# Layer norm, state-space scan and top-k router on eight cores: phase one of later tiles spread over more slots, the prologue reordered, the carry copied three pairs back

**Profile.** One profiled execution on the slowest core, in us unless ns is written; L12 is line 12 of the kernel. 1 busy time (PEld: TensorE's weight loads), 2 busy tenths in 40 slices (PEclk: granted clock), 3 DMA queues, 4 the chain that ended last, 5 costly groups with the idle time before them and its releaser, 6 DMA issues.

```text
span 1704.2 us, 50497 instructions; the slowest of 8 cores (1692.5 to 1704.2 us)
## 1 busy us (share of the span) xinstructions
PE 1400.4 (82%) x18576; PEld 972.4 (57%) x18576; DVE 1418.7 (83%) x1441; ACT 1087.7 (64%) x2346; POOL 1368.2 (80%) x651
## 2 busy tenths in 40 slices
PE   1356888888887888889898788988888788888897
PEld 1244656565665656656565565655656566666664
DVE  3338798989888979898978879898988899999897
ACT  2355757575758757676666775757576855555553
POOL 1005888888878969798888888888887899999998
PEclk9677999999999999999999999999999999999999
DMA  9434322222234221313132322222021411111110
GB/s 286 105 83 134 112 84 60 78 58 82 58 91 125 54 86 45 101 33 107 32 101 68 105 56 84 58 82 64 27 57 36 131 39 39 39 41 41 35 42 17
DMA packets 124036, 126.89 MB, mean 74 GB/s; under 512 B 75346, under 2 KB 108754, under 8 KB 121554
## 3 DMA queue, kind: packets, MB, share of 16 engines
q1 hardware_dynamic: 123794, 123.66, 25.9%
HBM read 89.80 MB, written 33.82 MB: 73 GB/s over the span
## 4 chain that ended last, share of the span: by engine, by line
PE 35%; DVE 20%; issue 17%; ACT 13%; POOL 8%; DMA 4%; SPq 1%; DVEq 1%; ACTq 0%; POOLq 0%
DVE ring L813 16%; PE be L459 14%; PE acc L488 11%; ACT ring L676 7%; POOL ring L897 5%; DMA xns<-stg 3%; PE scr L388 3%; PE fpj L408 3%; ACT bd L637 2%; DVE bns L755 2%; POOL us L884 2%; DVE f L820 2%; PE acc L480 2%; PE scr L437 1%; ACT xt_sb L554 1%
## 5 line engine op out<-in xcount | busy, mean ns | idle before, releaser
L813 DVE TENSOR_TENSOR_SCAN ring<-ring,hst,be 128x512 f32<-128x512 f32 x1024 | 1237.8, 1262 | 186.5 <-PE be L459 114.7
L897 POOL TENSOR_TENSOR ring<-ring,crep 128x1024 f32<-128x1024 f32 x512 | 1204.5, 2367 | 204.1 <-DVE ring L813 201.8
L676 ACT ACTIVATE ring<-dts,a_neg 128x512 f32<-128x512 f32 x1024 | 674.3, 709 | 57.9 <-DVE ring L813 57.7
L459 PE MATMUL be<-bd,uts 64*128 64x128 f32 x8192 | 615.0, 291 | 66.6 <-DVE ring L813 63.3
L459 PEld LDWEIGHTS be<-bd,uts 64*128 64x128 f32 x8192 | 518.4, 193 | 225.0 <-issue 224.2
L488 PE MATMUL acc<-ring,idf 64*64 64x256 f32 x8192 | 571.7, 395 | 9.5 <-POOL ring L897 9.5
L488 PEld LDWEIGHTS acc<-ring,idf 64*64 64x64 f32 x8192 | 277.0, 135 | 141.9 <-issue 23.8
L661 ACT ACTIVATE hst<-ring 128x2 f32<-128x2 f32 x384 | 76.9, 200 | 235.1 <-DVE ring L813 230.8
L884 POOL TENSOR_TENSOR us<-dts,xnt 128x512 f32<-128x512 f32 x64 | 81.3, 1270 | 80.9 <-ACT dts L649 78.0
L408 PE MATMUL fpj<-wcat,xn 128*128 128x224 bf16 x512 | 77.1, 277 | 50.8 <-ACT stg L572 30.3
L567 ACT ACTIVATE xn<-scr 128x512 bf16<-128x512 f32 x96 | 57.3, 597 | 87.3 <-PE fpj L408 71.8
(11 more groups left out here) (79 smaller groups left out, 528.4 us busy)
## 6 DMA issues: line engine op xcount, KB each, us to landing
xt_sb<-x SPq DMA_DIRECT2D x14, 2048.0 KB, 8.6
xns<-stg SPq DMA_DIRECT2D x128, 128.0 KB, 2.3
xnt<-xns SPq DMA_DIRECT2D x64, 256.0 KB, 3.4
crep<-bcs SPq DMA_DIRECT2D x32, 512.0 KB, 4.7
xnp<-xns SPq DMA_DIRECT2D x128, 128.0 KB, 3.1
out<-f SPq DMA_DIRECT2D x128, 128.0 KB, 2.5
ring<-wcat SPq DMA_DIRECT2D x4, 896.0 KB, 16.9
bd<-x SPq DMA_DIRECT2D x1, 2048.0 KB, 32.1
```

Source lines behind the costliest of these rows:

```text
L459: mi = T.matmul(be[q & 1][:, h * 512 + c * 128 : h * 512 + (c + 1) * 128], half(uts, g & 1)[h * 64 : h * 64 + 64, c * 128 : (c + 1) * 128] ...
L676: A.activation(half(aE[q % 3], i), half(dts, g & 1), AF.Exp, bias=0.0, scale=a_neg[:, n : n + 1]).then_inc(a_ex, 1)
L813: V.tensor_tensor_scan(half(hE[q % 3], i), half(aE[q % 3], i), be[q & 1].rearrange("p (t n) -> p n t", n=2)[:, i, :], hst[:, n : n + 1], O ...
L897: G.tensor_tensor(hC[q % 5], hE[q % 3], crep[:, j * 1024 : (j + 1) * 1024], Op.mult).then_inc(g_c, 1)
```

**Timings so far.**

| | us |
|---|---|
| median of 3 runs | 1707.37 |
| lowest, highest | 1707.15, 1709.48 |
| the profiled execution | 1705.79 |
| its span, slowest core | 1704.2 |
| spans of the 8 cores | 1692.5 to 1704.2 |

**Reference program.**

```python
xn = _layernorm(x)                       # x: (4, 2048, 4096), over the channels
# state-space part
xp = einsum('bld,rd->blr', xn, x_proj_w) # 128 + 16 + 16 rows
dt = softplus(einsum('blr,dr->bld', xp[..., :128], dt_proj_w) + dt_proj_b)
B, C = xp[..., 128:144], xp[..., 144:160]
dA, dBx = exp(dt[..., None] * A), dt[..., None] * B[:, :, None, :] * xn[..., None]
h = dA_t * h + dBx_t                     # scan over 2048 time steps, 16 states a channel
y = einsum('bdn,bn->bd', h, C_t) + D * xn
# router part
scores = softmax(xn @ router_weight.T + router_bias)   # 64 experts
topk_w, topk_idx = top_k(scores, 8)
ffn = xn * topk_w.sum(-1) + w_dense @ expert_bias
out = x_in + y + ffn
```

**Modification.** Later tiles (beside the scan): the 8 groups of four transposes come in every second slot in place of every slot, and a group of four projection matmuls is cut into two slots of two; the four normalisations stand three slots apart in place of one; the steps behind them move to later slots, and a tile starts every 27 slots in place of 28. In the loop, ACT copies the carry of pair q-3 rather than q-2 in slot q, and POOL makes `us` of the next group one slot earlier. Prologue: small loads go first, later x tiles and the `dtw`/`eb` loads further back; statistics run two tiles ahead and normalisation alternates with the copies out of PSUM; all diagonal tiles of the first block are made by DVE, one instruction a pair in place of eight.

```diff
-FS = 28
-VDIAG = (0, 1, 2, 3, 5, 7)
+FS = 27
...
     def sync_program():
-        sp_x(0)
         SY.dma_start(a_neg[:, :], d_alog[:, :]).then_inc(l_set, 16)
...
+        sp_x(0)
         for i in range(4):
             SY.dma_start(ring[:, i * 1792 : (i + 1) * 1792],
                          d_wcat[:, i * 1792 : (i + 1) * 1792]).then_inc(l_w[i], 16)
-        for r in range(1, NTT):
-            sp_x(r)
-        SY.dma_start(crep[:, 0:DH], d_dtw[:, :]).then_inc(l_dw, 16)
-        SY.dma_start(crep[0:NE, DH : 2 * DH], d_eb[:, :]).then_inc(l_dw, 16)
+        sp_x(1)
+        sp_x(2)
         for r in range(NTT):
             for i in range(4):
                 sp_spill(r, i)
+            if r == 0:
+                sp_x(3)
             if r == 1:
+                SY.dma_start(crep[:, 0:DH], d_dtw[:, :]).then_inc(l_dw, 16)
+                SY.dma_start(crep[0:NE, DH : 2 * DH], d_eb[:, :]).then_inc(l_dw, 16)
+            if r == 2:
                 sp_x(NTT)
...
# tensor_program, main loop
             for r, ph in slots(q):
-                if 13 <= ph < 21:
-                    pe_tr(r, ph - 13)
-                if 15 <= ph < 23:
-                    pe_pj(r, ph - 15)
-                if ph == 24:
+                if 12 <= ph < 28 and ph % 2 == 0:
+                    pe_tr(r, ph // 2 - 6)
+                if 15 <= ph < 31:
+                    pe_pj(r, (ph - 15) // 2, (ph - 15) % 2)
+                if ph == 33:
                     pe_xt2(r)
-                if ph == 27:
+                if ph == 36:
                     pe_wt(r)
...
# act_exp
-        if q >= 2 and (q - 2) // NJ // NDC < NK - 1:
-            act_hst(q - 2)
         if q >= 3:
             A.wait_ge(v_sc, 2 * q - 4)
+            if (q - 3) // NJ // NDC < NK - 1:
+                act_hst(q - 3)
...
# scalar_program, prologue
         for r in range(NTT):
+            if r + 1 < NTT:
+                act_chain(r + 1)
             if r >= 1:
                 act_xp(r - 1)
-            act_ev(r, 0)
-            act_ev(r, 2)
+            for p in range(4):
+                act_ev(r, 2 * p)
+                if r + 1 < NTT:
+                    act_norm(r + 1, p)
+                if r >= 1 and p == 1:
+                    act_xt2(r - 1)
+                    act_sm(r - 1)
+                    act_mean(r - 1)
...
# scalar_program, main loop
-                if 10 <= ph < 14:
-                    act_norm(r, ph - 10)
-                if 15 <= ph < 23:
-                    act_ev(r, ph - 15)
-                if ph == 24:
+                if ph in (10, 13, 16, 19):
+                    act_norm(r, (ph - 10) // 3)
+                if 14 <= ph < 30 and ph % 2 == 0:
+                    act_ev(r, ph // 2 - 7)
+                if ph == 32:
                     act_xp(r)
-                if ph == 26:
+                if ph == 35:
                     act_xt2(r)
...
# dve_diag
-        for c in range(NTT):
-            for i in (0, 1):
-                vi = V.tensor_scalar(diag_of(j, c).rearrange("p (t n) -> p n t", n=2)[:, i, :], id64[:],
-                                     bnat[:, c * N + 2 * j + i : c * N + 2 * j + i + 1], None, Op.mult)
-        vi.then_inc(v_db, 1)
+        V.tensor_tensor(bd[:, j * 512 : (j + 1) * 512].rearrange("p (c t n) -> p c t n", c=NTT, n=2),
+                        id64[:].unsqueeze(1).unsqueeze(3).to_broadcast([128, NTT, 64, 2]),
+                        bnat[:, 0:64].rearrange("p (c n) -> p c n", c=NTT)[:, :, 2 * j : 2 * j + 2]
+                        .unsqueeze(2).to_broadcast([128, NTT, 64, 2]), Op.mult).then_inc(v_db, 1)
...
# vector_program, prologue
-        for m in range(8):
-            dve_bn(0, m)
+        for r in (0, 1):
+            for m in range(8):
+                dve_bn(r, m)
...
# gpsimd_program
-            if j == 3 and g + 1 < NG:
+            if j == 2 and g + 1 < NG:
                 pool_u(g + 1)
```

More of the change, by code:

```diff
@@ L53, in scratch_order @@
                 r, ph = (k + 1) * NTT + c, s - c * FS
-                if 13 <= ph < 21:
-                    add(("tr", r, ph - 13))
-                if ph == 24:
+                if 12 <= ph < 28 and ph % 2 == 0:
+                    add(("tr", r, ph // 2 - 6))
+                if ph == 33:
                     add(("xt2", r))
-                if ph == 27:
+                if ph == 36:
                     add(("wt", r))
@@ L350, in sync_program @@
             for r, ph in slots(q):
-                if 16 <= ph < 20:
-                    sp_spill(r, ph - 16)
+                if 16 <= ph < 24 and ph % 2 == 0:
+                    sp_spill(r, ph // 2 - 8)
                 if r == NTT and ph == 9:
                     sp_x(r + 1)
-                if ph == 22 and r + 2 < NK * NTT:
+                if ph == 28 and r + 2 < NK * NTT:
                     sp_x(r + 2)
-                if ph == 27:
+                if ph == 37:
                     sp_bc(r)
-                if ph == 30:
+                if ph == 40:
                     sp_wr(r)
-                if ph == 32 and r % NTT == NTT - 1:
+                if ph == 41 and r % NTT == NTT - 1:
                     sp_ws(r // NTT)
@@ L393, in pe_tr, with pe_pj @@
             ti.then_inc(p_scr, 1)
-    def pe_pj(r, i):
+    def pe_pj(r, i, part=None):
         if i == 0 and r >= 1:
@@ L405, in pe_pj @@
             T.wait_ge(a_scr, drained(("tr", r, i)))
-        for m in range(4):
+        for m in range(4) if part is None else (2 * part, 2 * part + 1):
             dc = 4 * i + m
@@ L409, in pe_pj @@
                           wc3[:, dc, :], start=(dc == 0), stop=False, skip_group_check=True)
-        if i == 7:
+        if i == 7 and part != 0:
             mi = T.matmul(fpj[:, 160:224], ones[:], rb_row[:], start=False, stop=True,
                           skip_group_check=True)
-        mi.then_inc(p_pj, 1)
+        if part != 0:
+            mi.then_inc(p_pj, 1)
     def pe_xt2(r):
@@ L449, in pe_b @@
             if k:
-                T.wait_ge(a_db, 2 + (k - 1) * NJ + j + 1)
-            elif j in VDIAG:
-                T.wait_ge(v_db, VDIAG.index(j) + 1)
+                T.wait_ge(a_db, (k - 1) * NJ + j + 1)
             else:
-                T.wait_ge(a_db, j // 2 - 1)
+                T.wait_ge(v_db, j + 1)
         if q >= 2:
@@ L630, in act_diag @@
     def act_diag(k, j):
-        if k:
-            A.wait_ge(p_b, (k * NDC - 1) * NJ + j + 1)
+        A.wait_ge(p_b, (k * NDC - 1) * NJ + j + 1)
         for c in range(NTT):
@@ L686, in scalar_program @@
         for r in range(NTT):
+            if r + 1 < NTT:
+                act_chain(r + 1)
             if r >= 1:
                 act_xp(r - 1)
-            act_ev(r, 0)
-            act_ev(r, 2)
-            if r >= 1:
[L692 to L708, removed]
+            for p in range(4):
[6 more added lines that the diff above has]
+                    act_mean(r - 1)
+            if r >= 1:
                 act_wt(r - 1)
@@ L716, in scalar_program @@
         act_ut(0)
-        A.wait_ge(a_xp, NTT)
         A.wait_ge(v_set, 2)
@@ L722, in scalar_program @@
             act_exp(q)
-            if q == 1:
-                act_diag(0, 4)
-                act_diag(0, 6)
             if j == 3 and g + 1 < NG:
@@ L744, in scalar_program @@
                     act_mean(r)
-                if ph == 29:
+                if ph == 38:
                     act_wt(r)
@@ L845, in vector_program @@
             dve_ev(r, 3)
-            for m in range(8):
-                if r and r + 1 < NTT:
-                    dve_bn(r + 1, m)
             if r >= 1:
@@ L852, in vector_program @@
             dve_ev(r, 7)
-            for m in range(8):
-                if r == 0:
-                    dve_bn(1, m)
+            if r + 2 < NTT:
+                for m in range(8):
+                    dve_bn(r + 2, m)
         dve_mx(NTT - 1)
@@ L859, in vector_program @@
         dve_w(NTT - 1)
-        for j in VDIAG[1:]:
+        for j in range(1, NJ):
             dve_diag(j)
```

**Effect.** Run time went down by 4.5%.

The changed kernel takes 1632.19 us (median of 4 runs, 1630.7 to 1634.28) beside 1708.42 us before (4 runs, 1707.15 to 1710.86): ratio 0.9554, 95% interval 0.9535 to 0.9572, or 76 us less. The profiled execution's span is 1630.9 us; the cores lie between 1624.4 and 1630.9 us, where they lay between 1692.5 and 1704.2 us.

The account below looks back on a forecast made before the run. POOL was taken to bound the last block, and other engines' bursts to set the pace in the three before. Gains of 39 (transposes), 13 (loosened waits) and 18 us (prologue) made 70 us, so 1637 us, range 1600 to 1678 us.

Parts of the forecast that it names:

- The floor: Last block, no phase one beside the scan: POOL bounds the kernel, and a slot takes at least 2.68 us.
- POOL's idle time in the three blocks: Three blocks before the last: POOL idles 10.2 of 60 us, so about 190 us at most to win.
- PE's burst: Slots with transposes: PE spaces them 3.09 us apart; halving its extra work brings each under 2.68 us, saving 39 us.
- Carry copy, earlier us and spread normalisations: Loop: these three changes loosen waits of ACT and PE, put at 13 us together as an estimate.
- Statistics keep their loss: Eight statistics slots a tile in the loop: they stay on DVE, so no gain was forecast there.
- The prologue, 8 us off the wait for the first store and 10 us off the rest: Before the loop: two loads fewer ahead of the first spill and early statistics save 18 us.
- The warned-of cost: Prologue: the first copies now wait for tile 1's statistics, set against the gain there; no separate size given.
- The way to a slower kernel: Loop: each of 16 slots stays at 3.09 us, losing 39 us more; about 1715 us, slower given 0.06.
- the two that it named: Overlapping neighbouring tiles: steps 33 and 36 were said to fall on the next tile's statistics; no separate size given.

**Why the prediction was right, and where its steps were off.**

1637 us was forecast and 1632 us measured. Prologue and loop each came near their terms (18 and 52 us forecast; 22.9 us, and 47.1 us with the last block, measured in the traces). Inside the loop the terms were not what happened, and that their sum came out is in part luck.

**The main cause.** The three blocks that carry a later tile's phase one went from 1212.8 to 1168.4 us, 44.4 of the 76 us. Two things did it together: a tile's transposes, projections, copies and stores no longer stand in successive slots close behind its normalisations, and ACT and POOL deliver earlier (the carry copied three pairs back, `us` made one slot earlier). The first alone is worth 11.4 us, the second alone nothing. It is the long slots that shrank most: slots of more than 4 us, mean of the cores, stood 103 us above the floor of 2.68 us before (42 slots) and stand 76 us above it now (36), 27 of the 44 us. The other part is the prologue: with it alone the kernel took 1682.67 us beside 1705.25 us, 1.35% less, and the loop was unchanged (1211.3 beside 1212.8 us).

**The floor.** POOL's 2.68 us a slot where no phase one runs beside the scan was right: the last block went only from 347.2 to 344.5 us, 2.69 us a slot. POOL's idle time in the three blocks, put at about 190 us from 10.2 of 60 us over 1190 us, comes to 202 us by that sum, and core 1 had 200; 154 are left.

**PE's burst, priced at 39 us (0.41 us in each of 8 slots of 12 tiles).** The place was right, and both numbers of the step were off. Two neighbouring slots 3.09 us apart stood for all; the mean over slots 13 to 22 of a tile (all cores, blocks 1 and 2) was 3.46 us, with slot 18 at 4.6 us in the mean of the tiles and at 6.7 us in the first. And the new slots did not fall under the floor: slots 12 to 26 average 2.90 us. The front as a whole, old against new with all else as changed, is worth 1212.9 - 1168.4 = 44.5 us. Moving the transposes and what hangs on them, still packed, from slots 13-20 to 20-27 gives 29.7 us of it, spreading the normalisations about 1 us, spreading transposes, projections and stores 13.7 us. And even of these 13.7 us, 11.3 lie in one slot a block, the last tile's slot 25, in which ACT waits for a store when they are packed (7.9 us, and 4.1 us when they are spread). So at the new place packing as such, the thing that the forecast priced, costs little; how much of the 29.7 us was PE's load at the old place is open.

**What was missed in it: the wait for the stores.** A few of the costliest slots were not PE's load. A load in SyncE's list waited for POOL, the store of the transposed tile stood behind it, and ACT waited for its buffer; 1.7 us at ACT grew into 4.6 us at DVE. TensorE's clock helped it grow: PE, held up behind ACT, was busy 0.59 of 3 us, was then granted 1.2 GHz (0.54 over the next 3 us), and its 16 matmuls for a slot took 2.02 us instead of 1.16. With the tile's front as before, all else as changed and four store buffers in place of two, no copy waited: the three blocks took 1194.0 instead of 1212.9 us, the slots of 7.2 us fell to 4.4, and the time that the three blocks ran at a granted 1.2 GHz fell from 95 to 72 us (mean of the cores; 76 us in the kernel before, 67 in the changed one). So some 19 us of what looks like PE's burst there is this chain, with the lower clock behind it. In the kernel before it was weaker: ACT of core 1 waited 5.8 us for the stores in the loop, where it waited 12.2 us in the kernel with the old front and the two small edits, so its price in the kernel before is not measured. In the changed kernel ACT does not wait for a store at all: the copies stand two slots apart.

**Carry copy, earlier us and spread normalisations, put at 13 us together as an estimate.** Mis-sized, and wrong as a separate term. Undone singly in the changed kernel, carry and us give back 14.6 and 15.2 us of loop; undone together 31.5 us. On the kernel before they give nothing (ratio 0.9982, 0.9963 to 1.0002): in the first tile of a block slot 13, where they help, gets shorter, 3.7 to 2.4 us, but slot 18, the one with the wait for the store, goes from 6.7 to 7.2 us and slot 26, with a later step, from 5.6 to 6.7 us. And the new slot layout without them is worth 11.4 us instead of 44.5. Layout and edits need each other: 11.4 us for one, 0 for the other, 44.4 us for both. The forecast's sum held, by luck, because the joint worth was near the two terms' sum, 52 us; one that had judged either alone by the same terms would have been far off.

**Statistics keep their loss.** Right: slots 0 to 7 average 3.09 us before and 3.14 us after.

**The prologue, 8 us off the wait for the first store and 10 us off the rest.** Right in kind: the 21.4 us wait for the first store is 2.3 us now. The warned-of cost is there as well: the first copies stand behind tile 1's statistics, which begin when its x has arrived, 32.8 us into the span. The first scan comes 22.9 us earlier, 5 us more than forecast. Three large loads have gone from ahead of the first store, the fourth x tile, `dtw` and `eb`, and not two; how the 22.9 us divide between load order, statistics and diagonals was not run.

**The way to a slower kernel**, each of the spread slots as long as a packed one, did not come about: they take 2.90 us, not 3.09. The later steps do meet the next tile's first slots, though of the two that it named only the one at 33 falls on statistics (slot 6), and the one at 36 behind them (slot 9); slot 8 of a tile takes 4.7 us where it took 2.4, but before the change the same steps made slot 26 of 5.9 us. Their wider gaps are worth nothing either way: with the old front, and carry, us and later steps as changed, the three blocks took 1212.9 us against 1211.3 with none of these changed.

**Left open.** Why seven slots of distance, with the transposes still packed, are worth 29.7 us. The wait for the store can be only a part of it: all of the wait was worth 18.9 us at the old place, and at the new place it is still there in one tile of four. Nor is the part of the clock measured by itself, and neither the kernel before nor the new layouts were run with four buffers.

**What to carry to other kernels.**

Where in-order lists of several engines are coupled slot by slot, a burst can cost more than its own length over the floor, as other engines' late arrivals add to it. So judge spreading it and loosening its neighbours' waits as one change, and measure a small edit again after the burst is gone; here two edits worth nothing before were worth 31 us after it. Look at the longest slots of a burst, not at a typical pair, and follow each back: a store held up in a queue behind a load that waits for another engine looks like compute until its buffer's wait is found. And see whether PE's own instructions are longer in such a slot than in the next: here the lower clock came behind a stall.

**What the runs showed of the hardware that was not expected.**

DVE's `scalar_tensor_tensor` on one element a partition took 219 ns in the prologue, with POOL idle beside it, and 2.1 us in each of the twelve tiles of the loop (kernel before, core 1). There it lies over a product of POOL that began before it:

```profile
630.74 2.37 POOL L897 TENSOR_TENSOR ring<-ring,crep 128x1024 f32<-128x1024 f32 x1 [0.57 <-DVE ring L813]
```

```profile
631.01 2.12 DVE L779 SCALAR_TENSOR_TENSOR wdt<-smx 128x1 f32<-128x1 f32 x1
```

The two end within 0.02 us of each other, at 633.13 and 633.11 us, and so do all twelve. The scans, which read one operand from PSUM, run beside POOL's products at 1.26 us all along. The Trainium skill, "SBUF — State Buffer", the section on the two separate sides, states that a DVE operation with two SBUF inputs and a GpSimd one that reads SBUF take a shared port pair as an exclusive lock: whichever starts first has it for its whole length, and the other waits. The trace agrees with that for the 128x1 operation, 2.12 us beside 219 ns, and no run here was made to test it.
